# Masking step 1's attention by match-and-replace, with one flag sum per four tiles

## The chip, the cores and the metric

The kernel runs on one core of one Trainium2 chip. The metric is the device time of one execution in microseconds (us), as the median of several. Engines are called as in the profile: PE (matmul), PEld (its weight loads), DVE (vector), ACT (scalar), POOL and SP; DVEq is DVE's sequencer.

## What is computed

A graph block of two layers over 2048 nodes of 256 features. The part that matters here is in the first layer, which runs two steps. Each step takes the current node features Xa (at first the normed input, then the result of step 0), makes a 2048 x 2048 matrix of logits, keeps of each row the largest entries that together hold 90% of its softmax (the nucleus), and multiplies:

```
logits = Q @ W2 @ K.T                       # Q = Xa @ W1, K = Xa @ W3
idx    = argsort(-logits, axis=1)
csum   = cumsum(softmax(sorted logits), axis=1)
k_i    = sum(csum < 0.9, axis=1) + 1         # kept per row; equal entries in order of index
A      = softmax(where(kept, logits, -inf), axis=1)
Xa     = A @ Xa
```

Beside it run two products with the adjacency matrix in each step. The second layer (adjacency products, edge softmax, gates) follows and takes no part in the change.

## The kernel before

**Tiles.** The 2048 rows are 16 tiles of 128 rows (one row per partition, 2048 entries each); T = 0 to 15 are the tiles of step 0, T = 16 to 31 those of step 1. Four tiles are a quad, two are a pair (pair k has tiles 2k and 2k + 1). `ew_of(T)` holds the exponentials of a tile (buffers ew, or in odd quads aux, u12, xt and others), `em_of(T)` the masked ones; only two `em` buffers exist, the last two tiles of a step overwrite old `ew` buffers.

**The search (DVE).** For a quad, `probe_round` guesses for each row a threshold (`cur`) and measures with one pass per tile the mass of the entries at or above it (L862); the bounds `lo` and `hi` close in on the place where the mass reaches `target`, 90% of the row's sum. Step 1 makes 8 rounds for its first quad and 6 for each later one. Then `settle` (L896) takes per tile the entries below `hi` (L902) and the eight largest of them (L904, MAX8, into `top8`), and walks down these eight: the first whose mass from above reaches the target gives the row's threshold `tf`. If even the eighth does not bring the mass to the target, the row is marked in `short` (L910).

**The masks of step 1 (DVE).** Entries of a row can be exactly equal, and then only the first few of them belong to the nucleus. So `keep_ranked_pair` (L983) numbers the entries equal to `tf` by a running sum over the row and keeps those up to the row's quota: five instructions over 2048 entries in `rank_ties` (L951) and one, with a sum, in `keep_ranked` (L962). Its total mass with all entries equal to `tf` goes to `mass`. `flag_ranked` (L969) flags a tile if some row is short and stays below the target even with all its equal entries. The last pair of step 1 is masked otherwise: `mask` (L927, all entries at or above `tf`), and then `drop_ties` (L934) for both tiles, always.

**Checks.** Whether a flag is set in any of the 128 partitions is summed by POOL (`any_flag`, L373, a PARTITION_ALL_REDUCE per pair); `check_pair` (L1125) has DVE wait for it (s_fa), load the sums into registers and branch. For each tile of a flagged pair it loads that tile's flag, and for an unsettled one a second; `retry` (L1009) then settles the tile once more (L902, L904 and some twenty small instructions), masks it (L931), looks whether a row is still missing (transposes, four register loads, a branch around a loop of 42 halvings), and `drop_ties` follows. After the check, `release_pair` (L1147) writes 1/kept and so releases the pair to PE (s_em), which transposes the masked tiles (L1466) and multiplies them.

**Order around it.** For each later quad of step 1 DVE runs: `begin`, `first_guess`, masks of the first pair of the quad before, `row_max` of a coming tile (L840), check, release, three rounds; masks of the second pair, `row_max`, check, release, three rounds; `finish_search`. In step 0 the check is handed to the first round after the masks, and stands ahead of its fourth pass (L860). Between releases PE also makes the logits of coming tiles and, for ten tiles of step 1, the product `s_again`; POOL adds results to z, in one queue with the flag sums.

## Time and profile before

| | us |
|---|---|
| median of 3 runs (lowest, highest) | 1572.03 (1570.68, 1575.12) |
| the profiled execution | 1573.1 |
| its span | 1571.3 |
| DVE busy | 1224.6 (78%) |
| PE busy | 1153.6 (73%) |
| ACT busy | 560.8 (36%) |
| POOL busy | 236.2 (15%) |

The span is the time between the first and the last recorded instruction; the profiled execution's own time is 1.8 us more. The chain that ended last is followed back from the last instruction, at each step to what released it; its shares say which engine's work set the end. "Issue" is time in which an engine had nothing that the profile shows to wait for: it includes time of the sequencer, such as register loads and branches.

### The profile page before, as it was taken

Reading aid. Unit: us, or ns where it says so; the run is one execution under the profiler, and the core shown is the slowest. Engines: PE = TensorE matmul, PEld = TensorE weight load, DVE = VectorE, ACT = ScalarE, POOL = GpSimd, SP = SyncE. Lnnn points to the kernel's source line nnn. Section 1 sums busy time; section 2 is a strip of 40 time slices with the busy share of each in tenths; the row PEclk is TensorE's granted clock in tenths of the full one; section 3 lists DMA queues with packets and bytes.
Section 4 is the critical chain, followed back from the end, with each engine's and each line's share of the span. In section 5 each row is a group of like instructions: output and inputs, shape, how many; then the busy total and the mean of one; then the engine's idle time right before and its main releaser. Section 6 shows DMA issues by size and latency. Waiting matters only on the chain.

```text
span 1571.3 us, 13653 instructions
## 1 busy us (share of the span) xinstructions
PE 1153.6 (73%) x4532; PEld 809.1 (51%) x4532; DVE 1224.6 (78%) x1946; ACT 560.8 (36%) x1244; POOL 236.2 (15%) x149
## 2 busy tenths in 40 slices
PE   3788798499673989990889288913950459999998
PEld 2456577377552745440545154502540347888887
DVE  2689868878786089997989898978969891677774
ACT  3455344145120357940577156710010024111110
POOL 0000010110110100200011021100120350444430
PEclk9889899799796999995999689966975689999999
DMA  5023111121100010210000001000020000122221
GB/s 161 1 94 108 68 68 38 44 68 38 61 8 4 11 57 7 94 67 34 34 34 34 34 30 39 34 34 0 27 81 0 25 0 1 57 91 86 70 87 37
DMA packets 22598, 73.22 MB, mean 47 GB/s; under 512 B 2896, under 2 KB 11024, under 8 KB 16368
## 3 DMA queue, kind: packets, MB, share of 16 engines
q1 hardware_dynamic: 16192, 60.86, 11.2%
q10 hardware_dynamic: 4608, 6.29, 1.1%
q0 software_dynamic: 1712, 5.12, 1.0%
q8 instruction: 30, 0.49, 0.1%
q14 instruction: 56, 0.46, 0.1%
HBM read 63.87 MB, written 8.39 MB: 46 GB/s over the span
## 4 chain that ended last, share of the span: by engine, by line
DVE 57%; PE 28%; issue 9%; ACT 3%; DVEq 1%; POOL 1%; DMA 1%; ACTq 0%; POOLq 0%
PE pM L1356 24%; DVE junk L862 18%; DVE low L902 5%; DVE top L904 5%; DVE low L958 4%; DVE nmax L840 3%; PE pL L1356 2%; DVE low L942 2%; PE pM L1466 1%; DVE low L956 1%; DVE em L967 1%; DVE em L931 1%; DVE junk L960 1%; DVE stats L801 1%; DVEq L1130 1%
## 5 line engine op out<-in xcount | busy, mean ns | idle before, releaser
L1466 PE MATMUL pM<-ident,em 128*128 128x128 f32 x448 | 67.4, 300 | 290.2 <-DVE dinv L1151 289.2
L1356 PE MATMUL pM<-g,adjb 128*128 128x512 f32 x512 | 222.9, 592 | 0.5 <-ACT g L592 0.5
L560 ACT ACTIVATE emt<-pM 128x512 f32<-128x512 f32 x128 | 70.5, 596 | 427.8 <-PE pM L1466 427.8
L1466 PEld LDWEIGHTS pM<-ident,em 128*128 128x128 f32 x448 | 58.5, 155 | 306.3 <-DVE dinv L1151 297.0
L862 DVE SCALAR_TENSOR_TENSOR junk<-ew,cur 128x2048 uint8<-128x2048 f32 x88 | 204.7, 2380 | 5.4 <-issue 4.6
L1356 PEld LDWEIGHTS pM<-g,adjb 128*128 128x128 f32 x512 | 97.1, 190 | 117.7 <-issue 115.8
L1356 PE MATMUL pM<-r,emt 128*128 128x256 f32 x512 | 128.3, 407 | 8.6 <-ACT emt L560 8.6
L1356 PE MATMUL pM<-xc,adjb 128*128 128x257 f32 x512 | 120.5, 389 | 7.2 <-ACT ew L502 4.9
L1356 PE MATMUL pM<-xc,emt 128*128 128x256 f32 x512 | 123.1, 395 | 3.4 <-ACT emt L560 2.4
L1356 PEld LDWEIGHTS pM<-r,emt 128*128 128x128 f32 x512 | 102.9, 205 | 31.5 <-issue 9.8
L1356 PE MATMUL pM<-r,adjb 128*128 128x258 f32 x512 | 114.2, 380 | 1.2 <-issue 1.0
L1356 PE MATMUL pM<-g,em 128*128 128x257 f32 x512 | 114.0, 379 | 0.5 <-DVE em L1305 0.5
L1356 PEld LDWEIGHTS pM<-xc,adjb 128*128 128x128 f32 x512 | 98.8, 195 | 25.8 <-issue 5.5
L1356 PEld LDWEIGHTS pM<-xc,emt 128*128 128x128 f32 x512 | 100.3, 199 | 22.8 <-issue 6.5
L1356 PEld LDWEIGHTS pM<-r,adjb 128*128 128x128 f32 x512 | 96.8, 189 | 16.5 <-issue 1.3
L1356 PEld LDWEIGHTS pM<-g,em 128*128 128x128 f32 x512 | 96.8, 189 | 15.3 <-DVE em L1305 0.9
L464 POOL TENSOR_TENSOR ew<-g,gs 128x2048 f32<-128x2048 f32 x16 | 83.0, 5192 | 140.1 <-DVE em L1305 100.1
L392 POOL TENSOR_TENSOR xc<-xc,tz 128x256 f32<-128x256 f32 x32 | 51.8, 1618 | 306.1 <-ACT tz L552 304.8
L840 DVE TENSOR_REDUCE nmax<-pL 128x1 f32<-128x2048 f32 x28 | 64.1, 2289 | 29.0 <-PE pL L1356 28.2
L1356 PE MATMUL pL<-kh,qs 128*128 128x512 f16 x112 | 48.4, 433 | 42.1 <-ACT ew L502 25.7
L904 DVE MAX8 top<-low 128x8 f32<-128x2048 f32 x34 | 78.0, 2295 | 1.2
L512 ACT ACTIVATE aux<-adjb 128x128 uint8<-128x128 f32 x256 | 75.0, 298 | 1.4 <-ACT pub L543 1.4
(299 smaller groups left out, 1998.5 us busy)
## 6 DMA issues: line engine op xcount, KB each, us to landing
adjb<-in_adjt SPq DMA_DIRECT2D x48, 1024.0 KB, 4.8
pu_spill<-pub ACTq DMA_DIRECT2D x16, 256.0 KB, 2.2
pub<-pu_spill SPq DMA_DIRECT2D x16, 256.0 KB, 5.1
r<-in_x SPq DMA_DIRECT2D x1, 2048.0 KB, 8.8
z_spill<-aux POOLq DMA_DIRECT2D x16, 128.0 KB, 2.1
xc<-z_spill POOLq DMA_DIRECT2D x1, 2048.0 KB, 9.4
g<-in_x SPq DMA_DIRECT2D x1, 2048.0 KB, 10.7
out_x<-ew ACTq DMA_DIRECT2D x16, 128.0 KB, 1.7
```

Of the source, the lines that this page charges most:

```text
L392: pool.tensor_tensor(z[:, t, :], z[:, t, :], tz[:, h, :], ALU.add).then_inc(s_zs, 1)
L464: pool.tensor_tensor(sco[:, b, :].rearrange("p (t i) -> p t i", i=P), slb[:, bass.ds(t * P, P)].rearrange("p (a i) -> p a i", a=1).to_broa ...
L512: ins = act.activation(csj[:, j * P:(j + 1) * P], adjb[:, t % 2, j * P:(j + 1) * P], ACT.Copy, accum_out=cs[:, t, j:j + 1])
L560: act.activation(emt[:, 4 * c:4 * c + 4, :], pT[1 - c % 2][:, :], ACT.Copy).then_inc(s_et, 1)
L840: link(dve.tensor_reduce(nmax[:, c:c + 1], buf[:, :], AX.X, ALU.max))
L862: passes.append(mark(dve.scalar_tensor_tensor(like_ew(junk[:, t % 2, :], t), ew_of(t), cur[:, col(t), 0:1], ew_of(t), ALU.is_ge, ALU.mult, ...
L902: link(dve.scalar_tensor_tensor(like_ew(low[:, :], t), ew_of(t), last[:, col(t), 0:1], ew_of(t), ALU.is_lt, ALU.mult, accum_out=mass[:, co ...
L904: link(dve.max(top8[:, b, :], low[:, :]))
L942: link(dve.tensor_tensor_scan(rank, tie, tie, 0.0, ALU.add, ALU.max))
L958: link(dve.tensor_tensor_scan(rank, ranked(), ranked(), 0.0, ALU.add, ALU.max))
L1356: return pe.matmul(out, lhs, rhs, start=(k == 0), stop=(k == n - 1))
L1466: ins = pe.transpose(pT[1 - c % 2][:, m * P:(m + 1) * P], columns(em_of(T), T, i), ident[:, :])
```

## The change

Only the search part of the first layer is touched. (1) In step 1 the mask of a tile is made by two instructions, `keep_top`: a match-and-replace writes a copy of the tile in which the settled entries (those left in `top8`; the others of the eight have been overwritten by a large number) are 2.0, and one pass keeps what is at or above `hi` in that copy. It stands ahead of `begin` for the first pair, and serves the last pair too. (2) The flags of a quad are its `short` marks as they are; they are written once, at the end of `finish_search`, and POOL sums them once per quad. (3) A tile with a flag goes through `keep_short`: `mask`, `retry`, `drop_ties`. (4) `settle` ends early for the quads of step 1. (5) In step 0 the check stands behind all four passes of its round. The core of the diff:

```diff
+            def any_flags(k):
+
+                pool.wait_ge(s_fl, k + 2)
+                past_waits()
+                pool.partition_all_reduce(flagi[:, :, :], flags[:, :, :], P, ADD).then_inc(s_fa, 2)
+
...
-                any_flag(NP + k)
+                if k % 2 == 0:
+                    any_flags(NP + k)
...
-                    if meanwhile and len(passes) == 3:
-                        meanwhile(passes[-1])
                     passes.append(mark(dve.scalar_tensor_tensor(like_ew(junk[:, t % 2, :], t), ew_of(t), cur[:, col(t), 0:1], ew_of(t),
                                                                 ALU.is_ge, ALU.mult, accum_out=mass[:, col(t):col(t) + 1])))
+                if meanwhile:
+                    meanwhile(passes[-1])
...
+                if not ranks:
+                    link(dve.scalar_tensor_tensor(short[:, C], tf[:, C], TOP, short[:, C], ALU.is_gt, ALU.max))
+                    return
...
-            def rank_ties(T):
-
-                c, b = col(T), T % G4
-                rank = low[:, 0:N // 2].bitcast(F16)
-                side = low[:, N // 2:N].bitcast(I16)
-                link(dve.tensor_scalar(side, ew_of(T), tf[:, c:c + 1], SIDE, ALU.subtract, ALU.mult))
-                link(dve.tensor_scalar(ranked(), side, 0.0, 1.0 / N, ALU.is_equal, ALU.mult))
-                link(dve.tensor_tensor_scan(rank, ranked(), ranked(), 0.0, ALU.add, ALU.max))
-                dve.scalar_tensor_tensor(mass[:, c:c + 1], rank[:, N - 1:N], unit[:, c:c + 1], above[:, b:b + 1], ALU.mult, ALU.add)
-                link(dve.tensor_tensor(ranked(), rank, side, ALU.add))
...
-            def keep_ranked(T):
...
+            def keep_top(T):
 
                 c = col(T)
                 if T % NT < NT - 2:
                     dve.wait_ge(s_emu, NCH * (T - 1))
...
-                link(dve.scalar_tensor_tensor(em_of(T), ranked(), quota[:, c:c + 1], ew_of(T), ALU.is_lt, ALU.mult, accum_out=kept[:, c:c + 1]))
...
-            def flag_ranked(k):
-
-                T = 2 * k
-                C, B = parts(T, 2)
-                f = flags[:, k % 2, :]
-                link(dve.tensor_scalar(qa[:, B], tf[:, C], TOP, -BIG, ALU.is_gt, ALU.mult))
-                link(dve.tensor_tensor(mass[:, C], mass[:, C], qa[:, B], ALU.add))
-                link(dve.tensor_tensor(f[:, 0:2], mass[:, C], target[:, C], ALU.is_lt))
-                link(dve.tensor_tensor(f[:, 0:2], f[:, 0:2], short[:, C], ALU.mult))
-                dve.tensor_copy(f[:, 2:4], f[:, 0:2])
-                dve.tensor_copy(f[:, 4:6], f[:, 0:2])
-                link(dve.tensor_tensor(f[:, 6:7], f[:, 0:1], f[:, 1:2], ALU.add))
-                dve.nop().then_inc(s_fl, 1)
...
-            def keep_ranked_pair(k):
-
-                T = 2 * k
-                rank_ties(T)
-                keep_ranked(T)
-                rank_ties(T + 1)
-                flag_ranked(k)
-                keep_ranked(T + 1)
+                link(dve.match_replace(like_ew(low[:, :], T), top8[:, T % G4, :], ew_of(T), MARK))
+                link(dve.scalar_tensor_tensor(like_ew(em_of(T), T), like_ew(low[:, :], T), hi[:, c, 0:1], ew_of(T),
+                                              ALU.is_ge, ALU.mult, accum_out=kept[:, c:c + 1]))
+
+            def flag_quad(T):
+
+                C = parts(T, G4)[0]
+                link(dve.tensor_copy(flags[:, :, 4:6], short[:, C].rearrange("p (a n) -> p a n", a=2)))
+                dve.tensor_tensor(flags[:, :, 6:7], flags[:, :, 4:5], flags[:, :, 5:6], ALU.add).then_inc(s_fl, 2)
...
-                missing(T, chain, mass if NT <= T < 2 * NT - 2 else kept)
+                missing(T, chain)
...
-                    settle(hi, T, G4, main)
-                    C = parts(T, G4)[0]
-                    dve.tensor_scalar(unit[:, C], tf[:, C], float(N), None, ALU.mult)
-                    link(dve.tensor_scalar(quota[:, C], ties[:, C], 1.0 / N, None, ALU.mult))
-
-            def keep_pair(s, k):
+                    settle(hi, T, G4, main, ranks=False)
+                    flag_quad(T)
...
+            def flagged_pairs(k):
+
+                dve.wait_ge(s_fa, k + 2)
+                dve.nop().then_inc(s_vgo, 1)
+                return [count(k + h, 6) for h in range(2)]
+
+            def keep_short(k, flagged):
+
+                with dve.If(flagged):
+                    for T in (2 * k, 2 * k + 1):
+                        short_one = count(k, 4 + T % 2)
+                        with dve.If(short_one):
+                            mask(T, branch)
+                            retry(1, T, branch)
+                            drop_ties(T, branch)
+                            branch[3]()
...
+                    if s == 1:
+                        for t in (2 * k, 2 * k + 1):
+                            keep_top(t)
...
+                        half = ROUNDS // 2
+                        for h in range(2):
+                            if h == 1:
+                                for t in (2 * k + 2, 2 * k + 3):
+                                    keep_top(t)
+                            if more:
+                                row_max(T + G4 + 2 * h)
+                            if h == 0:
+                                flagged = flagged_pairs(k)
+                            keep_short(k + h, flagged[h])
+                            release_pair(k + h)
...
-                    keep_ranked_pair(k)
-                keep_pair(s, k + 1)
...
-                    T = 2 * k
-                    check_pair(s, k)
-                    release_pair(s, k)
-                    drop_ties(T + 2, main)
-                    check_pair(s, k + 1)
-                    release_one(T + 2)
-                    drop_ties(T + 3, main)
-                    release_one(T + 3)
+                    keep_top(2 * k)
+                    keep_top(2 * k + 1)
+                    flagged = flagged_pairs(k)
+                    keep_short(k, flagged[0])
+                    release_pair(k)
+                    keep_top(2 * k + 2)
+                    keep_top(2 * k + 3)
+                    keep_short(k + 1, flagged[1])
+                    release_pair(k + 1)
```

**DVE, masks of step 1's first pair (T = 16 and 17).** Of before, from the running sum of the second tile to the row maximum behind the pair (low and junk are scratch, flags is what POOL sums, em the masked tile):

```order
L958 SCALAR_TENSOR_TENSOR low<-junk 128x2048
L959 SCALAR_TENSOR_TENSOR mass<-low,unit,above 128x1
L960 TENSOR_TENSOR junk<-low 128x2048
L974 TENSOR_SCALAR qa<-tf 128x2
L975 TENSOR_TENSOR mass<-mass,qa 128x2
L976 TENSOR_TENSOR flags<-mass,target 128x2
L977 TENSOR_TENSOR flags<-flags,short 128x2
L978 COPY flags<-flags 128x2
L979 COPY flags<-flags 128x2
L980 TENSOR_TENSOR flags<-flags 128x1
L967 SCALAR_TENSOR_TENSOR em,kept<-junk,quota,ew 128x2048
L840 TENSOR_REDUCE nmax<-pL 128x1
```

The same place after, from the end of settling to the first mask:

```order
L917 TENSOR_TENSOR cut<-abv,target 128x32
L918 COPY_PREDICATED top<-cut,big 128x32
L919 TENSOR_REDUCE tf<-top 128x4
L922 SCALAR_TENSOR_TENSOR short<-tf,short 128x4
L967 COPY flags<-short 128x2x2
L968 TENSOR_TENSOR flags<-flags 128x2
L785 ISA
L960 MATCH_REPLACE low<-top,ew 128x2048
L961 SCALAR_TENSOR_TENSOR em,kept<-low,hi,ew 128x2048
```

The flags, of four tiles at once, now stand ahead of the masks, and nothing of them depends on the equal entries.

**DVE, the check of step 1's second pair (T = 18 and 19), after.** From the branch on the pair's sum into the work for a flagged tile:

```order
L1128 COMPARE_AND_BRANCH
L1100 TENSOR_LOAD flagi
L1100 ISA x2
L1131 COMPARE_AND_BRANCH
L939 SCALAR_TENSOR_TENSOR em,kept<-ew,tf 128x2048
L983 TENSOR_TENSOR again<-kept,target 128x1
L984 TENSOR_TENSOR again<-again,short 128x1
L985 CAST is_lo<-again 128x1
L993 COPY cur<-hi 128x1
L994 TENSOR_TENSOR qb<-hi,tf 128x1
L995 COPY_PREDICATED cur<-is_lo,qb 128x1
L907 SCALAR_TENSOR_TENSOR low,mass<-ew,cur 128x2048
```

One register load per tile instead of two, and one pass over 2048 entries (L939) ahead of what a retry was before.

**DVE, the first check of step 0, after** (before, the first TENSOR_LOAD stood between the third and the fourth pass, L862):

```order
L1066 TENSOR_TENSOR cur<-lo,step 128x4
L865 SCALAR_TENSOR_TENSOR junk,mass<-g,cur 128x2048 x2
L865 SCALAR_TENSOR_TENSOR junk,mass<-r,cur 128x2048 x2
L1100 TENSOR_LOAD flagi
L1100 ISA x2
L1108 COMPARE_AND_BRANCH
```

All four passes of the round are queued ahead of the wait.

## Rows read from the trace of the kernel before

**Rows 1.** The page's chain that ended last, by engine.
```profile
DVE 57%; PE 28%; issue 9%; ACT 3%; DVEq 1%; POOL 1%; DMA 1%; ACTq 0%; POOLq 0%
```

**Rows 2.** Windows: stretch, us, then busy us and instructions by engine, PEclk, DMA.
```profile
687.00:1266.00 579.00, 339.45 (x1160) 206.65 (x1159) 511.67 (x731) 190.56 (x240) 77.59 (x56) 0.80 0.09 32
```

**Rows 3.** Timeline of DVE, masks of tiles 20 and 21: start, us, what.
```profile
874.94 1.28 DVE L956 TENSOR_SCALAR low<-aux,tf 128x2048 int16<-128x2048 f32 x1
...
876.99 4.42 DVE L958 TENSOR_TENSOR_SCAN low<-junk 128x2048 f16<-128x2048 f16 x1
...
896.77 2.29 DVE L840 TENSOR_REDUCE nmax<-pL 128x1 f32<-128x2048 f32 x1
```

**Rows 4.** Timeline of DVE, the first of the settling passes of step 1's second quad.
```profile
849.24 2.35 DVE L902 SCALAR_TENSOR_TENSOR low<-aux,hi 128x2048 f32<-128x2048 f32 x1
...
851.63 2.29 DVE L904 MAX8 top<-low 128x8 f32<-128x2048 f32 x1
```

**Rows 5.** Waits of DVE, 560 to 1270 us: us in total, times, longest us.
```profile
DVE dinv L1151 <- issue: 28.4, 5, 11.1
DVE again L1005 <- issue: 12.9, 2, 7.7
...
DVE dinv L1156 <- issue: 3.6, 1, 3.6
```

**Rows 6.** Chain in order of time, one flag sum whose pair is not flagged.
```profile
894.26 0.03 DVEq L981
...
900.39 0.50 POOL flagi L376
...
901.71 3.25 issue
```

**Rows 7.** Chain in order of time, the check of tiles 16 and 17: its branches.
```profile
718.78 0.06 DVEq L1135
...
719.50 0.06 DVEq L1140
...
720.65 0.05 DVEq L1140
...
721.35 0.05 DVEq L1142
```

**Rows 8.** Timeline of DVE, first and last instruction of step 1's two retries.
```profile
721.44 0.16 DVE L1005 TENSOR_TENSOR again<-mass,target 128x1 f32<-128x1 f32 x1 [5.17 <-issue]
...
746.56 0.17 DVE L1151 RECIPROCAL dinv<-kept 128x2 f32<-128x2 f32 x1
...
1060.97 0.16 DVE L1005 TENSOR_TENSOR again<-mass,target 128x1 f32<-128x1 f32 x1 [7.73 <-issue]
...
1085.75 0.17 DVE L1151 RECIPROCAL dinv<-kept 128x2 f32<-128x2 f32 x1
```

**Rows 9.** Timeline of DVE, the end of step 1: masks of tiles 30, 31; last release.
```profile
1230.05 2.35 DVE L931 SCALAR_TENSOR_TENSOR ew<-xt,tf 128x2048 f32<-128x2048 f32 x1
...
1238.71 0.17 DVE L1151 RECIPROCAL dinv<-kept 128x2 f32<-128x2 f32 x1 [2.98 <-issue]
...
1266.38 0.16 DVE L1156 RECIPROCAL dinv<-kept 128x1 f32<-128x1 f32 x1
```

**Rows 10.** Timeline of DVE, step 0, around the check that stands ahead of pass four.
```profile
403.93 2.35 DVE L862 SCALAR_TENSOR_TENSOR junk<-r,cur 128x2048 uint8<-128x2048 f32 x1 [4.23 <-issue]
```

**Rows 11.** Timeline of PE, the transposes of tiles 16, 17 and 18.
```profile
746.78 1.97 PE L1466 MATMUL pM<-ident,em 128*128 128x128 f32 x8 [39.78 <-DVE dinv L1151]
...
778.68 1.04 PE L1466 MATMUL pM<-ident,em 128*128 128x128 f32 x8
...
811.83 1.09 PE L1466 MATMUL pM<-ident,em 128*128 128x128 f32 x8 [2.00 <-DVE dinv L1151]
```

**Rows 12.** Timeline of PE, tiles 30 and 31: the first transposes, the last product.
```profile
1261.92 1.03 PE L1466 MATMUL pM<-ident,ew 128*128 128x128 f32 x8
...
1277.87 3.72 PE L1356 MATMUL pM<-r,emt 128*128 128x256 f32 x16 [0.25 <-ACT emt L560]
```

More of the change, by code:

```diff
@@ L894, in near_end, with settle @@
                 link(dve.copy_predicated(cur[:, C, 0], is_hi[:, B], hi[:, C, 0]))
-            def settle(last, T, n, chain):
+            def settle(last, T, n, chain, ranks=True):
                 link, mark, done, fresh = chain
@@ L999, in halve, with missing @@
                     fresh()
-            def missing(T, chain, found=kept):
+            def missing(T, chain):
                 link, mark, done, fresh = chain
                 C, B = parts(T, 1)
-                link(dve.tensor_tensor(again[:, 0:1], found[:, C], target[:, C], ALU.is_lt))
+                link(dve.tensor_tensor(again[:, 0:1], kept[:, C], target[:, C], ALU.is_lt))
                 link(dve.tensor_tensor(again[:, 0:1], again[:, 0:1], short[:, C], ALU.mult))
@@ L1117, in keep_pair, with count, check_pair @@
                 link(dve.tensor_tensor(f[:, 0:2], f[:, 0:2], short[:, C], ALU.mult))
-                if s == 0:
-                    link(dve.tensor_tensor(f[:, 4:6], f[:, 0:2], f[:, 2:4], ALU.add))
-                else:
-                    link(dve.tensor_copy(f[:, 4:6], f[:, 0:2]))
+                link(dve.tensor_tensor(f[:, 4:6], f[:, 0:2], f[:, 2:4], ALU.add))
                 link(dve.tensor_tensor(f[:, 6:7], f[:, 4:5], f[:, 5:6], ALU.add))
                 dve.nop().then_inc(s_fl, 1)
-            def check_pair(s, k, latest=None):
+            def count(k, n):
+                return dve.value_load(flagi[0:1, k % 2, n:n + 1], min_val=0, max_val=4 * P)
+            def check_pair(k, latest=None):
                 T = 2 * k
-                def load(n):
-                    return dve.value_load(flagi[0:1, k % 2, n:n + 1], min_val=0, max_val=4 * P)
                 dve.wait_ge(s_fa, k + 1)
                 dve.nop().then_inc(s_vgo, 1)
-                flagged = load(6)
+                flagged = count(k, 6)
                 with dve.If(flagged):
@@ L1138, in check_pair, with release_pair @@
                     for i in range(2):
[L1139 removed]
+                        flagged_one = count(k, 4 + i)
                         with dve.If(flagged_one):
[L1141 removed]
+                            unsettled = count(k, i)
                             with dve.If(unsettled):
[L1143 removed]
+                                retry(0, T + i, branch)
                             drop_ties(T + i, branch)
                             branch[3]()
[L1147 removed]
+            def flagged_pairs(k):
[11 more added lines that the diff above has]
+                            branch[3]()
+            def release_pair(k):
                 T = 2 * k
@@ L1190, in _ @@
                         first_guess(T)
-                    half = (last if s == 0 else ROUNDS) // 2
-                    rounds = [range(half * h + 1, half * (h + 1)) if s == 0 or h == 0 else range(half + 1, ROUNDS) for h in range(2)]
-                    for h in range(2):
-                        if s == 0:
-                            keep_pair(s, k + h)
-                            probe_round(s, T, half * h, lambda latest: check_pair(s, k + h, latest))
-                        else:
-                            keep_ranked_pair(k + h)
+                    if s == 0:
+                        half = last // 2
+                        for h in range(2):
+                            keep_pair(k + h)
+                            probe_round(s, T, half * h, lambda latest: check_pair(k + h, latest))
+                            release_pair(k + h)
@@ L1210, in _ @@
-                        for n in rounds[h]:
-                            probe_round(s, T, n)
-                            if n == half * h + 1 and more:
-                                row_max(T + G4 + 2 * h + 1)
+                            elif h == 1:
+                                qk_low(1, 0, qk_banks[0])
+                                qk_low(1, 1, qk_banks[1])
+                            for n in range(half * h + 1, half * (h + 1)):
+                                probe_round(s, T, n)
+                                if n == half * h + 1 and more:
+                                    row_max(T + G4 + 2 * h + 1)
+                    else:
+                        half = ROUNDS // 2
+                        for h in range(2):
+                            if h == 1:
[6 more added lines that the diff above has]
+                            keep_short(k + h, flagged[h])
+                            release_pair(k + h)
+                            for n in range(half * h, half * (h + 1)):
+                                probe_round(s, T, n)
+                                if n == half * h + 1 and more:
+                                    row_max(T + G4 + 2 * h + 1)
@@ L1218, in _ @@
                 if s == 0:
-                    keep_pair(s, k)
-                else:
-                    keep_ranked_pair(k)
-                keep_pair(s, k + 1)
-                if s == 0:
+                    for h in range(2):
+                        keep_pair(k + h)
                     inverse_sums()
```

29 lines of the change are left out of this document (5 added, 24 removed).

## The prediction, made before the changed kernel ran

> **What bounds the kernel now.** I read the page's chain first, then a window over the part that is changed, then DVE's timeline in it. The chain gives DVE 57% of the span, twice PE's share [rows 1]. The changed part of step 1 runs from the end of the first quad's settling (687 us) to the last release (1266 us). In these 579 us DVE is busy for 512, PE for 339 [rows 2]. The reader should see that DVE is the serial engine here: masks, checks and rounds stand behind one another, and PE's idle time is its wait for a release. So what DVE spends in this stretch counts in full, and what POOL, ACT or PE spend counts only where DVE waits for it. DVE's own waits here are for the flag sums: 28.4 + 12.9 + 3.6 = 44.9 us in eight waits [rows 5].
>
> **What the change takes away.** Terms are counted from the profiled execution, 1573.1 us.
>
> Masks of seven pairs. Two masks and their flags run from 874.94 to 896.77, 21.8 us [rows 3]. Two `keep_top` take their place. Their second instruction is of the kind of L902, 2.4 us from start to start; a match-and-replace is in no row. The cheapest instruction over 2048 f32 entries is 1.28 us (L956), the dearest the running sum, 4.42 (L958) [rows 3]. Nearest is MAX8: it too reads 2048 f32 entries against eight values, in 2.29 [rows 4]. I take 2.3, so a pair costs 2 x (2.3 + 2.4) = 9.4, and seven pairs give 7 x 12.4 = 86.8 us less. The bounds move the 16 masks by -16 and +34 us.
>
> The low bound would need the faster mode of L956. The Trainium skill ("Vector Engine (DVE) Microarchitecture Reference", 5.1) lists copy, cast, tensor_scalar and tensor_tensor as the operations for which such modes are enabled, which speaks against it. By that rule the term stays 86.8; with the mode it would be about 101.
>
> Waits for flags. Between the write of the flags and the end of the sum lie 894.26 to 900.89, 6.6 us [rows 6]. The sum now starts at the end of settling, and two masks (9.4 us) run before DVE asks for it, so it is hidden; POOL has no other item due then. What cannot be hidden is DVE's own reading: a load with its branch is 0.7 us (718.78 to 719.50) [rows 7], two loads and a branch about 1.4. Of 44.9 us, 4 x 1.4 = 5.6 stay: 39.3 less. Part of the old wait comes after the sum: where the pair is not flagged, 3.25 us pass behind the branch [rows 6]; into flagged work it takes 0.05 (721.35, then 721.44) [rows 7, 8].
> The skill ("Runtime: NRT & Kernel Launch", Instruction fetch mechanics) says that a taken branch out of the fetched window stalls for a fetch; the trace agrees, and by it every pair that is skipped would pay some 3 us.
>
> The end. From 1230.05 to 1266.38 tiles 30 and 31 get mask and `drop_ties`; less two waits counted above (2.98, and the 3.6 of rows 5) that is 29.8 us [rows 9]. Two `keep_top` cost 9.4: 20.4 less.
>
> The two old retries of step 1, 25.1 and 24.8 us [rows 8], go here and come back below: 49.9 less. `settle` loses eleven small instructions per quad and gets three; 8 x 0.16 (a small one in rows 8) is 1.3 us, times four quads 5.2 less.
>
> Step 0. DVE stands idle for 4.23 us before the fourth pass because the check is ahead of it [rows 10]. Now the pass (2.3 us) fills that time. There are six such checks. I count four, since in the others PE works and not DVE: 9.2 less, with bounds of 0 and 13.8.
>
> Sum: 86.8 + 39.3 + 20.4 + 49.9 + 5.2 + 9.2 = 210.8 us less. With flagged work at zero that would be a large gain.
>
> **What the change adds.** A flagged tile of step 1 now costs a load and branch (0.7), a mask (2.4, cover: none) and all that a retry took (25.0, the mean of rows 8): 28.1 us, serial on DVE, and its pair's release waits behind it. The question is how many tiles are flagged. Before, a short row was forgiven if its equal entries reached the target; now every short row flags its tile. The trace shows only the unforgiven ones: two retries.
>
> The rest follows from the data. Worked out from the reference's inputs, 160 rows of step 0's A keep a single entry. Of these, 20 keep node 1182, 18 keep node 847 and 10 node 1645. Nodes that keep the same single node get the same row of Xa, so the same row of K, so the same logit in every row of step 1: each row has a group of 20, one of 18 and one of 10 exactly equal entries. Where the 90% point falls more than eight deep into a group, the eight settled entries cannot reach it, wherever `hi` stands, and the row is short by L910. Computed from the inputs, 37 rows are such, and they lie in every tile from 18 to 31 (1 to 5 rows each). Following the rounds of the search in the same way gives four more short rows, one of them in tile 17, and none in tile 16. The trace can be held against this. The same computation has two rows that even their equal entries do not save, in tiles 17 and 25. The trace's retries are one in the check of tiles 16 and 17 and one in the check of 24 and 25; and in the first the two branches after the pair's own are L1140 and again L1140, then L1142: the first tile was skipped and the second, 17, is retried [rows 7, 8]. So n = 15 flagged tiles: 15 x 28.05 = 420.8 us more.
>
> Tail: the last two tiles are released together. PE needs for both 1261.92 to 1281.59, 19.7 us [rows 12], where before 15.2 were left after the last release; DVE has other work first. I add 1.0, between 0 and 4.5. Jumping over tile 16's work: 0.5, at most 3.25 [rows 6].
>
> Total: 1573.1 - 210.8 + 420.8 + 1.5 = 1784.6. The profiled execution stands 1.1 above the median of the runs shown, so 1783.5, say **1784 us**, slower by 13%. A difference under about 0.3% could not be told from no change here.
>
> **The rivals.**
>
> (a) Few tiles are flagged, and the kernel is faster. The mechanism is the same branch: `keep_short` is skipped where all 128 rows settle within eight entries. Without flags the sum is 1784 - 421 = 1363, and each flagged tile adds 28; it decides at 7.5 tiles. If only the two that the trace shows were flagged, DVE would give 1419. Then PE takes over: from tile 16 to 17 it works 31.9 us, and at 811.83 it waits only 2.00 for its release [rows 11], so some 15 us come back (an estimate: 64 us of PE per pair against some 60 of DVE, in five pairs, with an uneven fit): about **1435 us**. For it: nothing in the trace shows the other thirteen. Against: the groups of equal entries, and the match of both retries. Chance 0.05.
>
> (b) The work per flagged tile or per mask is dearer: the match-and-replace is nearer to 4.42 us (+34), or POOL's additions to z fall beside the half-width passes of `drop_ties`. That gives about **1820 us**. For it: no row shows the instruction; against: MAX8's 2.29. Chance 0.08.
>
> (c) The single flag sum is late, because POOL has it in one queue with additions to z that wait for PE. It decides if POOL frees itself over 9.4 us after the flags; then at most 6.6 + 3 us per quad come back: **1820 us** at the very most, 1795 more likely. Against: DVE is now so slow that PE and POOL are done long before. Chance 0.05.
>
> (d) The change is made, but fewer short rows than computed (13 or 14 tiles), or a cheap match: about **1755 us**. Chance 0.04.
>
> **How the numbers follow.** Forecast 0.78; (a) 0.05, (b) 0.08, (c) 0.05, (d) 0.04. The range is that of n = 15: down by the cheap match and a little (1764), up by the dear one (1818). It leaves out (a), most of (d) and part of (b), and holds about 0.85. Slower by over 0.3% is all but (a): 0.94; faster 0.05; within 0.3% would need seven or eight flagged tiles, 0.01.
>
> **What would show it.** In the profile of the changed kernel: a MATCH_REPLACE row with 16 instructions near 2.3 us; L909 (MAX8) 47 times (32 tiles and 15 retries); the running sum of `drop_ties` 17 times (15 and the two of step 0); the four loads of `retry` 15 times; no waits of 5 us for flags in step 1; releases of pairs that come about 56 us later than the masks; PE's idle time in step 1 larger, at a lower granted clock, without a cost. It would be wrong if MAX8 is counted near 34 (two retries): then (a) holds. If the count is right and the time is not, a flagged tile costs something else than 28 us.

## The result, and the profile after

| | before | changed |
|---|---|---|
| median, us | 1571.89 | 1809.13 |
| lowest to highest, us | 1570.68 to 1575.12 | 1807.11 to 1809.94 |
| span of the profiled execution, us | 1571.3 | 1808.2 |

The ratio is 1.150, with a 95% interval of 1.1481 to 1.1519: slower by 15%. The forecast was 1784 us and the range 1764 to 1818, so sign and range held and the centre was 25 us low. The forecast's sum was counted from the profiled execution and gave 1784.6; the profiled execution took 1809.94 us, so the sum came out 25.3 too low.

The page of the changed kernel, first its heads and the shares of the chain, then some costly groups (line, engine, operation, output and input, count; after the bar busy us, mean ns of one, idle us before):

```profile
span 1808.2 us, 14251 instructions
...
PE 1162.7 (64%) x4532; PEld 816.9 (45%) x4532; DVE 1421.0 (79%) x2321; ACT 561.2 (31%) x1244; POOL 211.4 (12%) x145
...
DVE 49%; PE 37%; issue 5%; ACT 4%; DVEq 4%; POOL 1%; DMA 0%; ACTq 0%; POOLq 0%
...
L909 DVE MAX8 top<-low 128x8 f32<-128x2048 f32 x47 | 107.9, 2295 | 1.6
...
L950 DVE TENSOR_TENSOR_SCAN low<-junk 128x2048 f16<-128x2048 f16 x17 | 75.2, 4425 | 0.6
```

PE's work has not changed (1162.7 us, before 1153.6), while DVE has gained 196 us. The counts settle the question on which the forecast hung: 47 MAX8 (L909, which finds the eight largest entries of a row) are 32 tiles and 15 retries, 17 running sums (L950) are 15 flagged tiles and the two of step 0. In DVE's timeline every tile of step 1 but 16 goes through the flagged work.

The stretch that answers to [rows 2] now runs from 677.34, the first new mask, to 1501.97, the last release. The columns of the window view are the stretch, its length, then busy us and count of PE, PEld, DVE, ACT and POOL, PE's granted clock, the DMA share and GB/s:

```profile
677.00:1503.00 826.00, 340.29 (x1145) 207.79 (x1144) 709.65 (x1119) 189.75 (x238) 53.56 (x52) 0.71 0.06 22
```

PE does the same 340 us of work in 826 us as before in 579; its granted clock falls from 0.80 to 0.71. DVE waits for its logits for only 4.2 us in all (L845, further down), and once more through POOL, as will be seen. DVE's busy time grows by 198 us here.

The new masks of one pair, from the timeline of DVE (start, us, what), which take the place of the 21.8 us of [rows 3] (of the five instructions that the text ahead gives `rank_ties`, four run over 2048 entries, the fifth, L959, over one):

```profile
677.34 0.09 DVE L960 MATCH_VALUE_LOAD low<-top,ew 128x8 f32 x1
677.42 2.28 DVE L960 MATCH_REPLACE8 low<-top,ew 128x2048 f32<-128x2048 f32 x1
679.73 2.35 DVE L961 SCALAR_TENSOR_TENSOR em<-low,hi,ew 128x2048 f32<-128x2048 f32 x1
...
686.91 0.17 DVE L1027 TENSOR_SCALAR low<-zsum 128x4 f32<-128x4 f32 x1
```

A pair costs 9.57 us (677.34 to 686.91); 9.4 was forecast. The match-and-replace takes 2.28 us and 0.09 for loading its eight values.

Then a flagged tile, 17, in the same view. It starts after the longest wait of the whole step:

```profile
710.47 2.35 DVE L939 SCALAR_TENSOR_TENSOR em<-ew,tf 128x2048 f32<-128x2048 f32 x1 [17.69 <-issue]
...
714.08 2.35 DVE L907 SCALAR_TENSOR_TENSOR low<-ew,cur 128x2048 f32<-128x2048 f32 x1
...
716.47 2.29 DVE L909 MAX8 top<-low 128x8 f32<-128x2048 f32 x1
...
721.51 2.35 DVE L939 SCALAR_TENSOR_TENSOR em<-ew,tf 128x2048 f32<-128x2048 f32 x1
...
728.43 1.29 DVE L949 TENSOR_SCALAR junk<-ew,tf 128x2048 f16<-128x2048 f32 x1 [3.52 <-remote]
729.75 4.42 DVE L950 TENSOR_TENSOR_SCAN low<-junk 128x2048 f16<-128x2048 f16 x1
...
737.97 0.17 DVE L1141 RECIPROCAL dinv<-kept 128x2 f32<-128x2 f32 x1
```

Mask, second settling (L907, L909), mask again, the four loads with their branch (the 3.52), `drop_ties`: 27.5 us to the release. DVE's waits, 550 to 1505 us (us in total, times, longest), against [rows 5]:

```profile
DVE junk L949 <- remote: 51.4, 15, 3.6
DVE em L939 <- issue: 34.3, 13, 17.7
DVE nmax L845 <- PE pL L1350: 4.2, 4, 1.7
...
DVE ew L939 <- issue: 2.2, 2, 1.1
```

The waits of 5 us and more for a flag sum are gone but for one, of 17.7. The chain in order of time (start, us, what; lines left out are marked) shows where that one comes from:

```profile
690.20 7.74 PE pM L1350 x18
...
698.34 0.48 ACT tz L557
...
698.95 0.64 POOL xc L396
...
699.66 0.65 POOL xc L396
...
700.78 5.82 issue
706.60 0.55 POOL flagi L380
...
708.50 0.06 DVEq L1128
...
709.28 0.49 issue
...
710.38 0.05 DVEq L1131
```

The flags were written at 677.2. POOL gets to their sum only at 700.7, because in its queue the sixth tile's addition to z (L396) stands ahead of it, and that waits for PE's product and ACT's copy. Then come the 5.8 us in which POOL starts the sum, the sum, and DVE's reading of four flags, those of the two pairs and of tiles 16 and 17, 3.3 us with the jump. The 0.49 is the jump over tile 16's work, put at 0.5.

### The profile page after: what moved, and what is told of

It reads as the page before. It is cut to its first block, busy times and chain, and to the rows that moved or that the text cites. A ratio compares the mean times of both kernels' runs of the same rounds, so it can differ in the third digit from the quotient of the medians.

```text
span 1808.2 us, 14251 instructions
## 1 busy us (share of the span) xinstructions
PE 1162.7 (64%) x4532; PEld 816.9 (45%) x4532; DVE 1421.0 (79%) x2321; ACT 561.2 (31%) x1244; POOL 211.4 (12%) x145
## 4 chain that ended last, share of the span: by engine, by line
DVE 49%; PE 37%; issue 5%; ACT 4%; DVEq 4%; POOL 1%; DMA 0%; ACTq 0%; POOLq 0%
PE pM L1350 32%; DVE junk L865 10%; DVE low L907 6%; DVE top L909 5%; DVE em L939 4%; DVE low L950 4%; PE pL L1350 3%; DVE nmax L845 2%; DVE em L952 2%; DVEq L1001 2%; PE pM L1460 2%; DVE low L960 1%; DVEq L1100 1%; DVE junk L949 1%; DVE junk L951 1%
## 5 line engine op out<-in xcount | busy, mean ns | idle before, releaser
L1350 PE MATMUL pM<-r,emt 128*128 128x256 f32 x512 | 133.4, 418 | 8.4 <-ACT emt L565 8.4
L1350 PEld LDWEIGHTS pM<-r,emt 128*128 128x128 f32 x512 | 106.6, 213 | 32.7 <-issue 8.8
L909 DVE MAX8 top<-low 128x8 f32<-128x2048 f32 x47 | 107.9, 2295 | 1.6
L396 POOL TENSOR_TENSOR xc<-xc,tz 128x256 f32<-128x256 f32 x32 | 33.2, 1039 | 552.0 <-ACT tz L557 550.7
L845 DVE TENSOR_REDUCE nmax<-pL 128x1 f32<-128x2048 f32 x28 | 64.1, 2290 | 36.5 <-PE pL L1350 35.8
L939 DVE SCALAR_TENSOR_TENSOR em<-ew,tf 128x2048 f32<-128x2048 f32 x22 | 51.7, 2351 | 36.5 <-issue 25.4
L950 DVE TENSOR_TENSOR_SCAN low<-junk 128x2048 f16<-128x2048 f16 x17 | 75.2, 4425 | 0.6
```

Of the source, the lines that this page charges most:

```text
L845: link(dve.tensor_reduce(nmax[:, c:c + 1], buf[:, :], AX.X, ALU.max))
L909: link(dve.max(top8[:, b, :], low[:, :]))
L939: link(dve.scalar_tensor_tensor(like_ew(em_of(T), T), ew_of(T), tf[:, c:c + 1], ew_of(T), ALU.is_ge, ALU.mult, accum_out=kept[:, c:c + 1]))
L950: link(dve.tensor_tensor_scan(rank, tie, tie, 0.0, ALU.add, ALU.max))
L1350: return pe.matmul(out, lhs, rhs, start=(k == 0), stop=(k == n - 1))
```

## The experiments

Each was timed beside the kernel before, on the same chip; "before" had a median of 1571 to 1573 us in every group. A difference between medians of two groups is therefore good to some 2 us.

**The flagged work taken away: `x1_noshort`.** All of it, on the changed kernel.

```diff
-                            keep_short(k + h, flagged[h])
                             release_pair(k + h)
...
-                    keep_short(k, flagged[0])
                     release_pair(k)
...
-                    keep_short(k + 1, flagged[1])
                     release_pair(k + 1)
```

> The changed kernel without any work for flagged tiles (the branches and what is behind them are left out, the flag sums and their loads stay), so that short rows keep only what their eight settled entries give. Theory: the whole loss is the 15 flagged tiles. In the profile of the changed kernel they take 426 us from mask to release and some 6 us of loads and branches ahead of them; without them DVE's own sum gives 1809 - 432 = 1377 us. PE needs about 64 us for two tiles and their product, DVE then only about 47 or 72 between releases, so PE comes in: 1390 to 1410 us. Rival (the masks or the order cost the time, not the flagged tiles): above 1600 us.

1391.75 us (1391.4 to 1392.09), ratio 0.884 (0.8827 to 0.8862). So without flagged work the kernel is 181 us faster than before, where the forecast's sum for no flagged tile (1784 - 421 = 1363) would be 209 us faster; and the flagged work puts on 1809.13 - 1391.75 = 417.4, 27.8 per tile. The missing 28 us show in part as waits. These stand in DVE's list, 550 to 1100 us:

```profile
DVE dinv L1141 <- issue: 19.8, 4, 15.8
DVE nmax L845 <- PE pL L1347: 9.3, 4, 5.1
```

The first is the late flag sum again, now ahead of a release; the second is PE, which a faster DVE begins to wait for.

**Two flagged tiles: `x2_two`.** The forecast's rival (a), few flagged tiles, made by hand.

```diff
+                if k not in (8, 12):
+                    return
                 with dve.If(flagged):
-                    for T in (2 * k, 2 * k + 1):
+                    for T in (2 * k + 1,):
```

> The changed kernel with the work for flagged tiles only in tiles 17 and 25, the two that the trace of before shows as retried; the other thirteen flagged tiles keep what their eight settled entries give. It stands for the prediction's rival (a), 1435 us, and its price per tile. Theory: two tiles at 28.6 us on top of the kernel without any: that kernel plus 57 us if DVE is the bound, plus less than that if PE is, so 1425 to 1455 us. Rival (a flagged tile costs far more or less than 28 us): outside 1410 to 1480.

1448.83 us (1448.24 to 1449.43), ratio 0.921 (0.9189 to 0.9226): (1448.83 - 1391.75) / 2 = 28.5 per tile. With `x1_noshort` and the changed kernel it makes three points close to one line: none 1391.8, two 1448.8, fifteen 1809.1. The line crosses the time of before between the sixth and the seventh tile. The sum had put the crossing at 7.5 and rival (a) at 1435; both were too kind, the first by one tile (28 us), the second by 14 us. Some 14 of these are the late first flag sum, a wait of 16.6 us in this run, of which the forecast had 2.6.

**The late flag sum: `x3_poolfirst`.** One addition to z stands behind the sum and not ahead of it.

```diff
-            for j in range(LEAD):
+            for j in range(LEAD - 1):
                 z_s(j)
             for k in range(NP):
                 if k % 2 == 0:
                     any_flags(NP + k)
+                if k == 0:
+                    z_s(LEAD - 1)
...
```

> The changed kernel, with one edit on POOL: the first flag sum of step 1 stands ahead of the sixth tile's addition to z instead of behind it. Theory: the one wait of 17.7 us at the first check is POOL's, which stands behind an addition that needs PE's sixth adjacency product; the flags are written at 677.2, so the sum is done by about 690 with the additions of the fifth tile in front, and the wait falls to 2 or 3 us: 14 to 15 us faster than the changed kernel, 1795 us. Rival (the wait is the branch or the sum itself): no change, 1809 us.

1794.0 us (1790.08 to 1795.03), ratio 1.139 (1.1373 to 1.1411): 15.1 less than the change. POOL's timeline and DVE's waits of that run:

```profile
688.25 0.54 POOL L380 PARTITION_ALL_REDUCE flagi<-flags  x1 [6.38 <-issue]
697.47 1.35 POOL L396 TENSOR_TENSOR xc<-xc,tz 128x256 f32<-128x256 f32 x2 [8.67 <-ACT tz L559]
```

```profile
DVE em L941 <- issue: 19.7, 13, 3.2
```

The sum runs 18.35 us earlier (688.25 against 706.60), the longest wait is 3.2, and the addition costs nothing where it stands now. This is the mechanism of rival (c), at one place; at 15.1 us it is dearer than the 6.6 + 3 per quad that the rival had as its most.

**Step 0's part alone: `x4_check4`.** On the kernel before.

```diff
-                    if meanwhile and len(passes) == 3:
-                        meanwhile(passes[-1])
...
+                if meanwhile:
+                    meanwhile(passes[-1])
                 done(passes[-1])
...
```

> The kernel before with one part of the change alone: the check of a round in step 0 stands behind the fourth pass. Theory: the prediction's term of 9.2 us (four of the six checks, 2.3 us each): 1562.7 us. Bounds: 1572 (nothing, PE sets the end of step 0) and 1558 (all six).

1564.23 us (1561.15 to 1565.96), ratio 0.994 (0.9921 to 0.9954): 8.8 us, where 9.2 was forecast; which of the six checks give it was not looked at.

**A lighter flagged tile: `x5_light`.** The second settling and second mask are made only where a row is missing entries. For this the settling of a quad computes its ranks again (an edit left out here), which the theory puts at 1.3 us per quad.

```diff
-                            retry(1, T, branch)
+                            missing(T, branch)
+                            with dve.If(any_missing(branch)):
+                                retry(1, T, branch)
```

> The changed kernel with two edits: the settling of a quad computes the tie ranks again for all its rows, and a flagged tile is masked, looks whether a row is really missing entries (small operations, transpose, four loads) and only then does the settling and the second mask; `drop_ties` follows as before. My theory: in the changed kernel 13 of the 15 flagged tiles have no row that needs the second settling. In a flagged tile of its profile 713.44 to 724.45, 11.0 us, are that settling and second mask. 13 x 11.0 = 143 us go; 4 x 1.3 us of ranks, two further looks of 4 us and perhaps 0 to 3.5 us per tile for the jump over the longer skipped code come back: 1809 - 143 + 5 + 8 + 0 to 52 = 1679 to 1732, I expect 1690. The rival, that flagged tiles cost what they cost mostly through jumps and loads, gives over 1750; the rival that PE has become the bound in the stretch gives over 1720 at a higher clock.

1674.73 us (1670.54 to 1676.72), ratio 1.067 (1.0649 to 1.0696): 134 us less than the change, and below the theory's 1679 to 1732, whose low end had no cost for jumps. Its page and its waits, 560 to 1280 us:

```profile
L909 DVE MAX8 top<-low 128x8 f32<-128x2048 f32 x34 | 78.0, 2295 | 1.2
```

```profile
DVE junk L949 <- remote: 38.5, 11, 3.5
...
DVE again L983 <- remote: 6.1, 2, 3.1
```

34 MAX8 are 32 tiles and two retries: 13 of the 15 flagged tiles settled a second time for nothing. In the timeline the two that retry are tiles 17 and 25, the two that by the forecast's computation even their equal entries do not save. So in the other 13 the short rows do reach the target with their equal entries, which is the mechanism that the forecast gave. The jump over the longer skipped code adds little: loads and branch take 3.2 to 3.5 us where the retry is skipped (the 3.5 above), 3.1 where it follows, and 3.2 to 3.6 in the changed kernel. Even so the kernel is slower than before. Its tiles cost (1674.73 - 1391.75) / 15 = 18.9 us each on average, the two retried ones with the others.

**POOL's additions beside the last pair: `x8_shortadd`.** The last pair of the changed kernel takes 62.7 us from its first mask to the release, the six others 55.65 to 56.34. In that stretch POOL adds twice and DVE has two strange rows:

```profile
1443.47 6.58 POOL L452 TENSOR_TENSOR g<-g,beta 128x2048 f32<-128x2048 f32 x1
...
1453.06 6.54 POOL L452 TENSOR_TENSOR g<-g,beta 128x2048 f32<-128x2048 f32 x1
```

```profile
1448.04 2.04 DVE L910 TENSOR_TENSOR mass<-zsum,mass 128x1 f32<-128x1 f32 x1
...
1455.30 4.33 DVE L983 TENSOR_TENSOR again<-kept,target 128x1 f32<-128x1 f32 x1
```

Ends: 1450.08 beside 1450.05, and 1459.63 beside 1459.60. The run cuts POOL's additions to an eighth and leaves out the other seven eighths:

```diff
-                    pool.tensor_tensor(x_again[:, h:h + NT // 2, :], x_again[:, h:h + NT // 2, :],
-                                       beta[:, :].rearrange("p (a n) -> p a n", a=1).to_broadcast([P, NT // 2, D]),
+                    pool.tensor_tensor(x_again[:, h:h + 1, :], x_again[:, h:h + 1, :],
+                                       beta[:, :].rearrange("p (a n) -> p a n", a=1).to_broadcast([P, 1, D]),
```

> The changed kernel with the two additions of POOL L452 cut from 128x2048 to 128x256 (the rest of that addition is left out). In the changed kernel's profile both fall inside tile 30's flagged work: they run 1443.47 to 1450.05 and 1453.06 to 1459.60, and two small instructions of DVE end right with them (2.04 us at 1448.04, 4.33 us at 1455.30, where such an instruction takes 0.16). Theory: DVE waits for POOL's addition to end; without it the last pair takes 56.3 us as the others do and not 62.7, and the kernel about 1803. The rival, that the long instructions are an accident of the records, leaves 62.7 us and 1809.

1801.95 us (1800.25 to 1802.42), ratio 1.147 (1.1449 to 1.1494). The last pair takes 57.2 us (1437.46 to 1494.66), and the instruction that took 2.04 is back at its length:

```profile
1446.25 0.16 DVE L910 TENSOR_TENSOR mass<-zsum,mass 128x1 f32<-128x1 f32 x1
```

So 5.5 us of the last pair were a wait for POOL. The medians differ by 7.2; the two ratios' intervals overlap a little (up to 1.1494 here, from 1.1481 there), so the profile's 5.5 is the firmer number.

**Only the checks moved: `x6_hidden` and `x7_hidden2`.** On the kernel before: its masks, its flags per pair, and the change's other idea, the check behind passes, in step 1 too. The pair's release moves with it, behind the whole round.

```diff
...
                             if more:
                                 row_max(T + G4 + 2 * h)
-                            check_pair(s, k + h)
+                            probe_round(s, T, half * h, lambda latest: check_pair(s, k + h, latest))
                         release_pair(s, k + h)
                         if s == 1:
-                            probe_round(s, T, half * h)
+                            pass
```

> The kernel before with the checks of both steps behind more passes, and no other part of the change: step 0's check stands behind the fourth pass (as in the change), and in step 1 the check of a pair is handed to the first round of its half, so that it stands behind a pass (or four) and not ahead of it. Theory: the flag sums' waits in step 1 (44.9 us of which two fall at pairs that are not followed by a round) are covered by passes of 2.35 us each. 1564 (the run with step 0's part alone) less 38 us, plus 6 checks of 1.5 us of loads = about 1535. A rival: the release of a pair now comes a round later (about 10 us), PE starts later, its logits for the next row maximum are late, and DVE waits there: up to 12 us back, 1550. If nothing is gained, 1564, the wait was not for the sum but for the code behind the branch.

1546.68 us (1545.71 to 1548.32), ratio 0.985 (0.9831 to 0.9876). That is 24.9 us (1.5%) faster than the before of its group, where step 0's part alone gave 8.8; but it is 12 short of the 1535 of the theory, and the rival's 1550 is nearer. DVE's waits, 560 to 1280 us:

```profile
DVE inter L1062 <- ACT u L525: 14.4, 2, 7.2
DVE nmax L840 <- PE pL L1356: 7.9, 4, 3.3
```

The waits for flag sums between rounds are covered, and 22 us of waits for ACT and PE stand in their place, which `x4_check4` does not have. Moving the second row maximum, one place in the first half, was to tell whether its place was the cause:

```diff
...
-                            if n == half * h + 1 and more:
+                            if n == half * h + (2 if s == 1 and h == 0 else 1) and more:
```

> As the last, and the second row maximum of the first half stands one round later in step 1, so that PE has more time for its logits. If the waits for logits are what the later release costs, this gives up to 12 us less than the last run; if they are not, the same within 3 us; if the softmax of the next tiles is what comes late, a few us more.

1546.30 us (1545.82 to 1547.38), ratio 0.985 (0.9831 to 0.9874): the same. The waits for PE were 7.5 us, in two and not in four, so the place of that row maximum is not the cause of these waits.

**The check and the release earlier: `x9_hidden3`, `x10_rel3`, `x11_rel2`.** First the check alone, behind the third pass in step 1.

```diff
-                    if meanwhile and len(passes) == 3:
+                    if meanwhile and early and len(passes) == 3:
                         meanwhile(passes[-1])
...
+                if meanwhile and not early:
+                    meanwhile(passes[-1])
...
```

> The kernel before with the checks moved as in x6_hidden, but in step 1 behind the third pass of the round and not behind the fourth. x6_hidden left 14.4 us of waits for ACT's evaluations and 7.9 for PE's logits, which the kernel with step 0's part alone does not have. Theory: they come from the later release (a round of four passes later), so a release 2.35 us earlier gives back up to 2.35 us in each of the five waits, while the flag sum (6.6 us) is still covered by three passes (7.1 us): 1535 to 1542. The rival, that the waits are set by PE's and ACT's own work and not by the time of the release, gives 1546.

1550.90 us (1547.39 to 1551.91), ratio 0.987 (0.9845 to 0.9888): the theory's 1535 to 1542 fell. But the edit did not do what was meant: the release still stood behind the whole round (742.93 us, against 744.09 in `x6_hidden`), and what it brought were three waits of 1.3 to 2.0 us for the check. So the release was moved with it, behind the third pass, and in a second run behind the second. Against `x9_hidden3` (the release of step 0 stays where it was):

```diff
-                            probe_round(s, T, half * h, lambda latest: check_pair(s, k + h, latest))
-                        release_pair(s, k + h)
+                            probe_round(s, T, half * h, lambda latest: (check_pair(s, k + h, latest), release_pair(s, k + h)))
```

> As x9_hidden3, but the pair is also released there, behind the third pass of the round in step 1. In x9_hidden3 only the check was moved: the release still stood behind the whole round, 742.93 against 744.09 us in x6_hidden, so it did not test an earlier release. In x6_hidden ACT's last exponential of a quad (845.65) comes 38.1 us after the release of the pair ahead (807.52), and DVE's 7.2 us wait for ACT ends 18.6 us after it. Theory: the release sets that wait, so with a release some 3.3 us earlier the two waits for ACT shrink from 7.2 to about 4 us and those for PE's logits (7.9 us in four) by half; three flag waits of 1.3 to 2.0 us come back: 1541 to 1546. If ACT's and PE's own work sets them, the waits keep their length and the time is that of x9_hidden3, 1551.

1546.41 us (1545.3 to 1547.04), ratio 0.984 (0.9826 to 0.9853): the edge of the theory's 1541 to 1546, but not by its mechanism. The waits for logits went, those for ACT did not shrink from 7.2 to 4 each.

> As x10_rel3, one pass earlier: check and release behind the second pass. The release is 5.6 us earlier than in x6_hidden, but two passes (4.7 us) no longer cover the flag sum of 6.6 us and its four waits grow to 3 to 4 us each. Theory (the release sets the waits for ACT and PE): what is won there is lost at the flags, 1543 to 1551. If the release sets nothing, the flag waits add to x9_hidden3: 1556 to 1560.

1540.82 us (1540.57 to 1545.81), ratio 0.982 (0.9804 to 0.9836), below the 1543 to 1551 expected. DVE's waits of `x11_rel2`, 560 to 1280 us:

```profile
DVE dinv L1153 <- issue: 12.2, 3, 7.1
DVE inter L1064 <- ACT u L525: 9.6, 2, 4.9
```

| | PE's logits | ACT's evaluations | flags, at L1005/1007 and the releases |
|---|---|---|---|
| x6_hidden, release behind 4 passes | 7.9 | 14.4 | 10.1 |
| x10_rel3, behind 3 | 1.3 | 13.4 | 18.3 |
| x11_rel2, behind 2 | none | 9.6 | 22.0 |

The waits for logits go as the release comes earlier, those for ACT only slowly, and the flags take their part back. Why ACT's shrink so little, its timeline and DVE's in `x6_hidden` show:

```profile
752.70 1.97 ACT L502 ACTIVATE ew<-pL,nbias 128x2048 f32<-128x2048 f32 x1
...
845.65 1.97 ACT L502 ACTIVATE ew<-pL,nbias 128x2048 f32<-128x2048 f32 x1
```

```profile
744.09 0.17 DVE L1151 RECIPROCAL dinv<-kept 128x2 f32<-128x2 f32 x1
...
864.23 0.17 DVE L1062 TENSOR_SCALAR inter<-zsum 128x4 f32<-128x4 f32 x1 [7.19 <-ACT u L525]
```

The four exponentials of the quad begin 8.6 us after the release, take 93.0 us from the first to the last, and DVE goes on 18.6 us after the last. In `x11_rel2` the release is at 733.40, the exponentials at 741.30 and 834.07 (92.8 apart), and DVE goes on at 852.62, 18.6 later. The length of that sequence is the same in both, although the release of the quad's other pair comes 14.4 us earlier in `x11_rel2` (793.10 against 807.52); only its start moves with the first release, and as DVE arrives earlier too, little is won. So the sequence of PE and ACT behind a release, some 31 us per tile, is the next bound, right behind DVE. It is its length that counts and not PE's total work: in the same stretch of `x11_rel2` PE still waits 196.7 us for releases. It was not tried to shorten the sequence. The median of `x11_rel2` is the lowest of the kernels here that leave no work out, though its interval and that of `x6_hidden` still overlap (0.9836 and 0.9831).

## Why the prediction was right, and where it was 25 us off

**The count of flagged tiles: right.** Fifteen, all but 16, first 17. The argument from equal entries gave a number that the trace of before could not show (it shows two retries), and the whole sign hung on it: the three-point line above is at 1391.8 without flags. `x5_light` bears out the mechanism too: 13 of the 15 tiles need no entries beyond their equal ones.

**The price of a flagged tile: right.** 28.05 forecast; 27.8 by the difference of two medians, 28.5 by `x2_two`, and six pairs of 55.65 to 56.34 us in the profile.

**Masks: right.** 9.57 per pair against 9.4. The bounds of 1.28 and 4.42 for the match-and-replace were wide, and MAX8, the row taken as nearest by likeness (2.29), was within 0.1 us. The Trainium skill ("Vector Engine (DVE) Microarchitecture Reference", 5.1) has the faster modes enabled for copy, cast, tensor_scalar and tensor_tensor. The trace agrees: the match-and-replace takes 2.28 us for 2048 entries, the tensor_scalar of [rows 3] 1.28.

**Step 0: right.** The beginning of step 1 stands 9.1 us earlier in the changed kernel's profile (556.10 against 565.18), and `x4_check4` gives 8.8.

**The tail: right.** From the last release to the end it is 306.1 us, before 304.8: 1.3 more, 1.0 forecast.

**The waits for flags: the step that failed.** The forecast read "POOL has no other item due then", and left 5.6 us for four quads. In three of them it is so: the first mask comes 2.2 to 2.5 us late. In the first quad POOL does have an item, the addition to z of the sixth tile, which its program puts ahead of the sum, and which waits for PE. That was rival (c), which had been given 0.05 because "DVE is now so slow that PE and POOL are done long before". This holds once the first flagged pair has slowed DVE down, and not ahead of it: at 677 us nothing has been slowed yet. The wait was 17.69 us. Of it 2.6 were forecast: 1.4 for the pairs' loads, 0.5 for the jump over tile 16, and the 0.7 for tile 17's own flag that stands in the price of a flagged tile. The other 15.1 are the late sum (14.4, as the reading begins only at 707.18) and the load of tile 16's flag (0.7). `x3_poolfirst` gets 15.1 back by the medians, and 14.5 by its longest wait (3.2).

**The last pair: missed.** Its 62.7 us are 6.7 more than the mean of the other six. The forecast had POOL's additions beside half-width passes in rival (b), at 0.08; what it met were mainly two small instructions, which waited for the ends of two additions of 6.5 us. `x8_shortadd` gets 5.5 of it back.

**The rest.** Flagged work with its waits was put at 420.8 + 6.1 = 426.9 and measured 426.2 from masks to releases and 28.8 of waits ahead of them, 455.0: 28.1 more. Of these 15.1 are the wait at the first sum, 6.7 the last pair, and 6.3 are reading flags and what surrounds it, 0.4 us per tile. The remaining 2.8 us go the other way (28.1 - 2.8 = 25.3): they are the difference of all other terms together, which was not traced to any one of them.

**The range: held, but not by what it was drawn for.** Its bounds, 1764 and 1818, were the price of the match-and-replace, and that price was right. The 25 us upward are the late sum and the last pair, which the range did not have; that they fit into the room left for a dear instruction is luck.

**What the expected gain was worth.** The change has two ideas and a cost. Checks behind passes gain 8.8 us in step 0. Cheap masks with one sum per quad bring the rest of the 181 us of `x1_noshort`, some 172; but 49.9 of these are before's own two retries [rows 8], which would be gone there too if nobody were flagged, so the idea itself gains some 120 us. The cost is a settling-and-masking of 28 us for each tile that holds a row with more than eight equal or near entries at its cut, and on this data that is nearly every tile. 10 us of the 28 are useless in 13 tiles (`x5_light`, 134 / 13), but even without them the full price of the ranks, 21.8 us per pair with flags [rows 3], is lower than 9.6 and two times 18.9.

## What to carry to other kernels

A fast path with a slow one behind a branch is to be judged by how often the tile, not the row, takes the slow one: here some two rows in a hundred (41 of 2048, by the forecast's computation) flagged 15 of 16 tiles, and the count could be worked out from the data before anything was built. When a sum or a flag is asked for earlier, read the queue of the engine that makes it at that very place, item by item, and do so for the first turn of the loop by itself: the argument that the others are ahead by now holds only for later turns. Hiding a wait gains only until the next engine's sequence, which starts from the same release, is as long as one's own work.

## What the runs showed of the hardware

A match-and-replace of eight values over 2048 f32 entries takes 2.28 us, as MAX8 does (2.29), with 0.09 to load the values. A small DVE instruction (128x1, as a rule 0.16 us) issued while POOL adds 128x2048 f32 ended within 0.03 us of POOL's end in both cases, at 2.04 and 4.33 us, while MAX8 inside the first addition took its usual 2.29. It is not only small instructions that are held up. In `x5_light` a pass of 2048 entries (L939) began 3.6 us into such an addition and took 5.06 us instead of 2.35:

```profile
1343.26 5.06 DVE L939 SCALAR_TENSOR_TENSOR ew<-xt,tf 128x2048 f32<-128x2048 f32 x1 [1.44 <-issue]
```

```profile
1339.63 6.54 POOL L452 TENSOR_TENSOR g<-g,beta 128x2048 f32<-128x2048 f32 x1
```

POOL is held up as well: its additions took 6.58 and 6.54 us in the changed kernel, and 4.51 to 4.53 in `x1_noshort`. What decides who waits was not tried. Jumping over a retry's code cost 0.1 to 0.5 us in `x5_light` (four loads and their branch took 3.2 to 3.5 us with the jump, 3.07 without), whereas at a pair that is not flagged 3.25 us pass behind the branch [rows 6]; what makes these two differ was not tried.
